# Attention: ScalarE work spread over the heads, projections issued in two consecutive heads

## The diff under test

ScalarE's two-tile normalisations (xhat, xhat2, u, xres) become single-tile calls that are placed in different heads, and the copies of the projections move to later heads; VectorE's low parts move with them. On TensorE `project` becomes `project_q` and `project_k`, and `values` one tile a call, each pair in two consecutive heads. The high and low copies of x2T go from the end of a body to head (0, 1) of the next. GpSimd takes the roots of the two input norms ahead of `add_residual`.

```diff
@@ -319,10 +319,10 @@
                 pool.tensor_tensor(tiles, tiles, beta[:].to_broadcast([P, TB, D]), ALU.add).then_inc(xb_ready, 1)
                 wait(pool, xb_ready, p2 + 1)
                 pool.tensor_tensor(tiles, tiles, u[:], ALU.add).then_inc(x1_ready, 1)
+            if live(2) or live(-2):
+                in_roots(b, live)
             if live(-1):
                 add_residual(b - 1)
-            if live(2) or live(-2):
-                in_roots(b, live)
             if live(-1):
                 after_roots(b - 1)
             if live(1):
@@ -345,11 +345,11 @@
     def _(act):
         act.wait_ge(tiny_set, 2)
 
-        def normalise(dst, src, norm, done):
-
-            for i in range(TB):
-                last = act.activation(dst[:, i, :], src(i), ACT.Identity, bias=shift[:, norm, i:i + 1], scale=rstd[:, norm, i:i + 1])
-            last.then_inc(done, 1)
+        def normalise(dst, src, norm, i, done):
+
+            last = act.activation(dst[:, i, :], src(i), ACT.Identity, bias=shift[:, norm, i:i + 1], scale=rstd[:, norm, i:i + 1])
+            if i == TB - 1:
+                last.then_inc(done, 1)
 
         def exp(b, h, j):
             g = head(b, h, j)
@@ -382,14 +382,34 @@
             wait(act, x2T_full, b + h - 2)
             act.activation(zT[:], pv, ACT.Identity, bias=tiny[:, 0:1]).then_inc(zT_ready, 1)
 
-        def residual(p):
+        def residual(p, i):
 
             wait(act, t_ready, p)
             wait(act, v_ready, cap(p + 2, B))
-            for i in range(TB):
-                tile = col(p * TB + i)
-                last = act.activation(xres[:, i, :], tile_of(x1, p, i), ACT.Identity, bias=shift_x[:, tile], scale=rstd_x[:, tile])
-            last.then_inc(xres_ready, 1)
+            tile = col(p * TB + i)
+            last = act.activation(xres[:, i, :], tile_of(x1, p, i), ACT.Identity, bias=shift_x[:, tile], scale=rstd_x[:, tile])
+            if i == TB - 1:
+                last.then_inc(xres_ready, 1)
+
+        def rows_in(n, roots_of, i):
+
+            wait(act, in_root_done, ROOT_STEPS * (roots_of - FIRST + 1))
+            wait(act, xT_full, n)
+            normalise(xhat, lambda i: tile_of(x1, n, i), X_IN, i, xhat_ready)
+
+        def rows_ffn(m, roots_of, i):
+
+            wait(act, in_root_done, ROOT_STEPS * (roots_of - FIRST + 1))
+            wait(act, x2T_full, m)
+            wait(act, z_full, cap(2 * m + 5, 2 * B))
+            wait(act, lg_full, m)
+            normalise(xhat2, lambda i: tile_of(x1, m, i), FFN_IN, i, xhat2_ready)
+
+        def rows_after(m, i):
+
+            wait(act, after_root_done, ROOT_STEPS * (m + 1))
+            wait(act, x1_ready, m)
+            normalise(u, lambda i: t[:, i, :], AFTER, i, u_ready)
 
         def body(b, live):
             p, p2, p3, n, n2 = b - 1, b - 2, b - 3, b + 1, b + 2
@@ -398,42 +418,42 @@
                     at = (h, j)
                     if live(0):
                         exp(b, h, j)
+                    if at == (0, 0) and live(-2):
+                        rows_after(p2, 1)
+                    if at == (0, 1) and live(-3):
+                        wait(act, x2T_full, p3 + 1)
+                        act.activation(x2T_hi[:, :, col(p3 * S, S)], turn, ACT.Copy).then_inc(x2T_hi_ready, 1)
                     if at == (0, 2) and live(-1):
                         copy_z(p, 1)
-                    if at == (1, 0) and live(1):
-                        keep_v(n)
                     if at == (0, 3) and live(1):
                         turn_high(n)
                     if at == (0, 4) and live(-1):
-                        residual(p)
-                    if at == (0, 5) and live(1):
+                        residual(p, 0)
+                    if at == (0, 5) and live(-1):
+                        residual(p, 1)
+                    if at == (0, 7) and live(1):
                         qk_high(n, 0)
                     if at == (0, 7) and live(-3):
                         wait(act, lgT_full, p3 + 1)
                         wait(act, lg_full, p3)
                         wait(act, z_full, cap(2 * b, 2 * B))
                         act.activation(lgT, back[:, 0, :], ACT.Copy).then_inc(lgT_ready, 1)
+                    if at == (1, 1) and live(2):
+                        rows_in(n2, b, 0)
                     if at == (1, 2) and live(0):
                         copy_z(b, 0)
                     if at == (1, 3) and live(1):
+                        keep_v(n)
+                    if at == (1, 4) and live(2):
+                        rows_in(n2, b, 1)
+                    if at == (1, 6) and live(1):
                         qk_high(n, 1)
-                    if at == (1, 4) and live(-2):
-                        wait(act, in_root_done, ROOT_STEPS * (b - FIRST + 1))
-                        wait(act, x2T_full, p2)
-                        wait(act, z_full, cap(2 * b + 1, 2 * B))
-                        wait(act, lg_full, b - 2)
-                        normalise(xhat2, lambda i: tile_of(x1, p2, i), FFN_IN, xhat2_ready)
-                    if at == (1, 6) and live(-1):
-                        wait(act, after_root_done, ROOT_STEPS * b)
-                        wait(act, x1_ready, p)
-                        normalise(u, lambda i: t[:, i, :], AFTER, u_ready)
-                    if at == (1, 5) and live(2):
-                        wait(act, in_root_done, ROOT_STEPS * (b - FIRST + 1))
-                        wait(act, xT_full, n2)
-                        normalise(xhat, lambda i: tile_of(x1, n2, i), X_IN, xhat_ready)
-            if live(-2):
-                wait(act, x2T_full, p2 + 1)
-                act.activation(x2T_hi[:, :, col(p2 * S, S)], turn, ACT.Copy).then_inc(x2T_hi_ready, 1)
+                    if at == (1, 5) and live(-2):
+                        rows_ffn(p2, b, 0)
+                    if at == (1, 6) and live(-2):
+                        rows_ffn(p2, b, 1)
+                    if at == (1, 7) and live(-1):
+                        rows_after(p, 0)
 
         over_batches(body)
 
@@ -517,11 +537,15 @@
                         minus_max(at)
                     if live(0):
                         keep_turned(b, h, j)
+                    if (h, j) == (0, 1) and live(-3):
+                        batch = col(p3 * S, S)
+                        wait(dve, x2T_hi_ready, p3 + 1)
+                        dve.tensor_tensor(x2T_lo[:, :, batch], turn, x2T_hi[:, :, batch].bitcast(F32), ALU.subtract).then_inc(x2T_lo_ready, 1)
                     if (h, j) == (0, 3) and live(1):
                         turn_low(n)
                     if (h, j) == (0, 4) and live(-1):
                         norm_z(p, 1)
-                    if (h, j) == (0, 5) and live(1):
+                    if (h, j) == (0, 7) and live(1):
                         qk_low(n, 0)
                     if (h, j) == (1, 1) and live(-3):
                         wait(dve, lg_full, p3 + 1)
@@ -534,18 +558,14 @@
                         wait(dve, x_loaded, 16 * (b + 3))
                         wait(dve, in_root_done, ROOT_STEPS * (b - FIRST - 1) + STATS_READ)
                         statistics(X_IN, lambda i: tile_of(x1, b + 2, i), in_stat_done)
-                    if (h, j) == (1, 1) and live(-1):
+                    if (h, j) == (1, 2) and live(-1):
                         wait(dve, t_ready, p + 1)
                         wait(dve, after_root_done, ROOT_STEPS * (p - 1) + STATS_READ)
                         statistics(AFTER, lambda i: t[:, i, :], after_stat_done)
-                    if (h, j) == (1, 3) and live(1):
+                    if (h, j) == (1, 6) and live(1):
                         qk_low(n, 1)
                     if (h, j) == (1, 4) and live(0):
                         norm_z(b, 0)
-            if live(-2):
-                batch = col(p2 * S, S)
-                wait(dve, x2T_hi_ready, p2 + 1)
-                dve.tensor_tensor(x2T_lo[:, :, batch], turn, x2T_hi[:, :, batch].bitcast(F32), ALU.subtract).then_inc(x2T_lo_ready, 1)
 
         over_batches(body)
 
@@ -571,20 +591,23 @@
                     last = pe.transpose(turn[:, c, i * P:(i + 1) * P], src[:, i, c * P:(c + 1) * P], ident[:])
             last.then_inc(full, 1)
 
-        def project(n, h):
-            wait(pe, ctx_ready, n + 1)
+        def project_q(n, h):
             half = slice(h * P, (h + 1) * P)
             three(turn[:, 0, :], [((w_hi["q"][:, c, half], w_lo["q"][:, c, half]), (xT_hi[:, c, :], xT_lo[:, c, :])) for c in range(KC)],
                   [(qk_bias[:], pick[:, h:h + 1].to_broadcast([P, S]))])
+
+        def project_k(n, h):
+            wait(pe, ctx_ready, n + 1)
+            half = slice(h * P, (h + 1) * P)
             three(turn[:, 1, :], [((w_hi["k"][:, c, half], w_lo["k"][:, c, half]), (ctx_hi[:, c, :], ctx_lo[:, c, :])) for c in range(KC)],
                   [(qk_bias[:], pick[:, KC + h:KC + h + 1].to_broadcast([P, S]))]).then_inc(qk_full, 1)
 
-        def values(n):
-            for i in range(TB):
```

(29 more changed lines are left out.)

## The program it belongs to

```python
def layer(x, ctx):
    d = layernorm(x)
    q, k, v = d @ Wq.T + bq, ctx @ Wk.T + bk, ctx @ Wv.T + bv     # 16 heads of 16
    z = softmax(q @ k.T) @ v                                      # no scaling of the scores
    x = x + layernorm(z + d) * gamma + beta
    m = layernorm(x)
    logits = m @ gate.T                                           # 8 experts
    gates = logits * (logits >= kth smallest)
    return x + sum_e gates[e] * (gelu(m @ w1[e].T + b1[e]) @ w2[e].T + b2[e])
```

## The kernel as it stood

| what | value |
|---|---|
| time, median of 3 (lowest to highest) | 1954.05 us (1953.09 to 1955.73) |
| the profiled execution: its time, its span | 1952.72 us, 1950.9 us |
| experts, from about 470 us to the end | 1480 us |
| a steady stretch of attention, 180 to 270 us | TensorE busy 82.64 us, VectorE 84.81, ScalarE 66.74, GpSimd 53.01; granted clock 1.00; DMA share 0.70 |
| VectorE idle between 80 and 440 us, for transposes of probs | 17.9 us in 41 waits |
| ScalarE: exp of a head, two activations | 0.82 us |
| ScalarE: normalisation of two tiles | 1.08 us |
| TensorE: four transposes of probs | 0.66 us |
| the stack of q and k of one unit: first to last DMA issue, landing of one | 2.5 us, 4.8 to 6.4 us |

### Its profile

The page is one execution under the profiler, slowest core; times in us unless marked ns, Lnnn a source line. Parts: engine busy times, 40 slices in busy tenths (PEclk is TensorE's granted clock), DMA queues, the critical chain, the costliest instruction groups (busy, mean ns, idle before and its releaser), DMA issues.

```text
span 1950.9 us, 35312 instructions
## 1 busy us (share of the span) xinstructions
PE 1849.9 (95%) x12939; PEld 1649.1 (85%) x12939; DVE 1149.1 (59%) x2280; ACT 688.0 (35%) x1301; POOL 391.0 (20%) x683
## 2 busy tenths in 40 slices
PE   4999999895899999999999999999999999999998
PEld 3777777773788899999999999999999999999997
DVE  4999999994776654544444444444444445444444
ACT  2777777774222222222222222222222222222222
POOL 4456555655000301101100110011011001100000
PEclk9999999997899999999999999999999999999999
DMA  4776666772000200100010001001000100000000
GB/s 87 94 106 100 99 103 95 102 90 63 4 1 1 87 1 0 43 1 1 0 43 1 1 0 44 1 0 43 1 1 0 43 1 1 0 1 12 22 22 33
DMA packets 75863, 65.65 MB, mean 34 GB/s; under 512 B 38138, under 2 KB 67172, under 8 KB 73700
## 3 DMA queue, kind: packets, MB, share of 16 engines
q1 hardware_dynamic: 75748, 64.13, 18.2%
HBM read 30.46 MB, written 8.39 MB: 20 GB/s over the span
## 4 chain that ended last, share of the span: by engine, by line
PE 73%; DVE 1%; ACT 0%; issue 0%; DVEq 0%; ACTq 0%
PE psum L1008 36%; PE psum L995 36%; DVE stage L951 0%; DVE h_hi L897 0%; ACT h_raw L831 0%; PE psum L1035 0%; DVE h_lo L899 0%; PE psum L1055 0%; DVE w_lo L871 0%; ACT w_hi L823 0%; DVE x L907 0%; PE psum L1045 0%; DVE bit L945 0%; DVE tried L947 0%; DVE accept L941 0%
## 5 line engine op out<-in xcount | busy, mean ns | idle before, releaser
L831 ACT ACTIVATE h_raw<-psum,b 128x512 f32<-128x512 f32 x512 | 351.9, 687 | 1084.7 <-PE psum L995 1084.7
L897 DVE CAST h_hi<-h_raw 128x512 fp32r<-128x512 f32 x512 | 224.0, 437 | 691.9 <-ACT h_raw L831 688.5
L1008 PE MATMUL psum<-w_hi,h_hi 128*128 128x256 f32 x2048 | 575.7, 281 | 2.0 <-DVE h_lo L899 2.0
L1008 PE MATMUL psum<-w_hi,h_lo 128*128 128x256 f32 x2048 | 575.0, 281 | 0.0
L1008 PE MATMUL psum<-w_lo,h_hi 128*128 128x256 f32 x2048 | 574.6, 281 | 0.0
L995 PE MATMUL psum<-x2T_hi,w_hi 128*128 (+1 forms) x1024 | 409.1, 399 | 4.9 <-DVE w_lo L871 4.9
L1008 PEld LDWEIGHTS psum<-w_lo,h_hi 128*128 128x128 f32 x2048 | 390.7, 191 | 19.1
L1008 PEld LDWEIGHTS psum<-w_hi,h_hi 128*128 128x128 f32 x2048 | 384.4, 188 | 26.1 <-DVE h_lo L899 3.2
L995 PE MATMUL psum<-x2T_lo,w_hi 128*128 (+1 forms) x1024 | 404.9, 395 | 0.0
L995 PE MATMUL psum<-x2T_hi,w_lo 128*128 (+1 forms) x1024 | 398.7, 389 | 0.0
L1008 PEld LDWEIGHTS psum<-w_hi,h_lo 128*128 128x128 f32 x2048 | 384.4, 188 | 0.0
(11 more groups left out here) (159 smaller groups left out, 1477.7 us busy)
## 6 DMA issues: line engine op xcount, KB each, us to landing
qk_stk<-qk_hi SPq DMA_DIRECT2D x32, 256.0 KB, 4.7
qk_stk<-qk_hi SPq DMA_DIRECT2D x64, 128.0 KB, 5.9
qk_stk<-qk_lo SPq DMA_DIRECT2D x64, 128.0 KB, 6.2
stage<-in_w1T SPq DMA_DIRECT2D x8, 1024.0 KB, 4.8
stage<-in_w2T SPq DMA_DIRECT2D x8, 1024.0 KB, 6.9
x<-in_x SPq DMA_DIRECT2D x16, 256.0 KB, 2.7
ctx_raw<-in_ctxT SPq DMA_DIRECT2D x16, 256.0 KB, 3.7
z_rows<-z SPq DMA_DIRECT2D x32, 128.0 KB, 3.6
```

Source lines behind the costliest of these rows:

```text
L831: act.activation(h_raw[j % 2][:], h_bank[j % HB], ACT.Gelu_apprx_tanh, bias=b1_now[s][:, j:j + 1]).then_inc(gelu_done, 1)
L897: dve.tensor_copy(h_hi[j % HN][:], h_raw[j % 2][:]).then_inc(h_hi_done, 1)
L1008: last = pe.matmul(y_bank[y][:, c, :], a[j % HN][:, tok], m[s][:, j, :], start=(j == 0 and i == 0 and c % 2 == 0), stop=(j == JC - 1 and i ...
```

## On the chip

New time over old: 1.0151, so slower.

The changed kernel takes 1984.39 us against 1954.87 us: a ratio of 1.0151, 95% interval 1.0131 to 1.0171, so about 30 us more. Of its four executions one took 5125.93 us at a mean granted clock of 0.37; it lifts the median from 1984.00 to 1984.39 us and is left out of the ratio. The profiled execution took 1984.78 us, with a span of 1983.0 us. All of the difference lies in attention: the last xT_lo of the sixteen batches starts at 446.2 us in place of 414.4, which is 31.8 us later, while the first starts at 23.7 us in both.

The account below looks back on a forecast made before the run. It took VectorE to set attention's period, with at most 1.30 us a batch to gain; some 0.6 given back left net 0.6, times some 14 batches, 8 us off 1954: 1946 us, 1937 to 1956 8 times in 10.

Parts of the forecast that it names:

- 1.30 us of waits a batch: Attention: VectorE stands still 0.73 + 0.30 + 0.27 us of a 26.59 us batch for TensorE's transposes of probs; the most to gain.
- The waits behind the block of projections and behind the normalisations: VectorE's waits in attention: 0.73 and 0.30 us behind the v, q and k projections, 0.27 behind ScalarE's normalisations; to be broken up.
- The roots: Input norms' roots, 3.26 us on GpSimd, which ScalarE's normalisation of x after head (1, 1) needs; some 0.6 us given back.
- the later stack of q and k: DMAs stacking q and k for the attention scores: issue 2.5 us, landing about 6, claimed just in time.
- The way to the other side: Attention: late stack adds to the roots' wait, stalls 1.7 us a batch, about 1960 us; slower by over 0.2% given 0.13.
- the path through the roots: To the probsT copy of head (1, 2): roots 3.4, one tile 0.5, exp 0.8, transposes 0.7, about 5.5 us against VectorE's 4.9.

## Looking back

### Why the prediction was wrong

The main cause: the change put the copies of q and k from PSUM, the high part on ScalarE and the low part on VectorE, two heads later for unit 0, the first eight heads of a batch (from place (0, 5) to (0, 7) of the engines' lists), and three heads later for unit 1, the other eight (from (1, 3) to (1, 6)). With that the DMAs that stack them for the scores fell into one loop, two thirds of which is issuing and landing DMAs. Low part of unit 1, stack, score in (0, 5), low part of unit 0, stack, score in (1, 5), low part of unit 1: 9.77 + 6.11 + 9.82 + 2.73 = 28.43 us, against a batch of 26.59 us before. With two of the five DMAs of each stack left out, and every compute instruction in the place that the change gave it, the kernel took 1957.83 us in place of 1984.39, and its steady batches fell from 28.64 us on average to 27.29: 1.35 of the 2.05 us that the change had added to each. With the copies alone one head earlier, which opens the loop with all five DMAs, it took 1969.55 us, and its steady batches 27.93. Both point at the loop; that the rest, 0.7 us a batch with the short stacks, is local waits is read from the trace and not shown by a run.

Point by point:

- That VectorE sets the period, and that the change can take at most its 1.30 us of waits a batch, held as a bound for the kernel before. It said nothing of what would set the period afterwards. After the change VectorE was busy for 80.04 of 90 us where it had been for 84.81.
- The waits behind the block of projections and behind the normalisations were to go. The one at (1, 2) fell from 0.30 to 0.14 us, but the one at (1, 1) grew from 0.73 to 1.22, the one at (1, 6) from 0.27 to 0.59, and (0, 6) got a new one of 1.17. Taking the new wait of TensorE in front of v away, with v one head later, moved VectorE's waits to other heads and left the time at 1983.23 us: in a loop, slack that is won beside it is given back.
- The roots, now on the path, were to give 0.6 us a batch back. ScalarE did stand for them, 2.0 us a batch. But in the batch traced its exp of head (1, 2) was still done at about 228.4 us, and TensorE, behind v, reached the transposes of that head at 229.30. With the first xhat two heads later, and v one head later, the kernel took 1983.47 us against 1983.23 with v later alone, so beside the loop the roots cost nothing. With the copies a head earlier VectorE waited 1.15 us a batch at (1, 2), behind the roots by the trace, about twice what was forecast. With the short stacks it waited less than 0.2 us there, so an open loop alone does not bring the roots onto the path.
- That the later stack of q and k, issued in 2.5 us and landing in about 6, is just in time: this is the step that failed. The prediction put its lateness at nothing and gave no time at which the score is due. The issue took 2.55 us and the landing about 6, as it said; what it lacked is what waits behind the score. For its own reader, VectorE's maximum of that head at 220.44 us, the score of 218.63 to 219.13 us was 1.3 us early. But in TensorE's order it stands ahead of the k projection, the gate product, an attend and the transposes of head (0, 6). From its start to the start of those transposes at 221.59, and their 0.66 us, are 3.6 us, and VectorE stood 1.17 us for them. By that the score was due at about 217.5 us, an estimate from these rows. And the lateness of one stack delays the low part that starts the other, which the prediction does not consider: TensorE's weight loads waited 15.4 us in 24 waits for the stacks, against 0.7 us in 2 before, and the steady batches took 28.64 us on average where the forecast comes to 26.0.
- The way to the other side that it named, that the later stack lands after its score is due and adds to the wait for the roots, had the late stack right. It gave it 1.7 us of waits a batch and 1960 us, as a wait of its own and not as part of a loop; the batch traced after the change had 2.98 us of waits, and the time was 1984.39.
- Its sum slipped besides: the 3.4, 0.5, 0.8 and 0.7 us of the path through the roots are 5.4 and not 5.5, so 0.5 us goes back, and 1.30 less that leaves 0.8 us a batch and not 0.6. Over 14 batches that is 11 us and some 1943 us, farther from what was measured.

The Trainium skill, "Perfetto Trace Analysis", section "Optimization Strategy", advises to find the gaps on the engine that one optimises for, to determine which semaphore it waits for, and to make those dependencies start sooner or complete faster. This case's traces agree for VectorE's wait at (1, 1) as far as the semaphore goes; with that dependency started sooner, by v one head later, the kernel took 1983.23 us in place of 1984.39, and so the gap's own releaser was not enough.

### What to carry to other kernels

When work that feeds a DMA is moved later in an in-order list, close the loop on paper: from the copy, through issue and landing, to the instruction that waits for it, then through everything that stands behind that instruction on its engine, back to the next such copy. The latest time for a waiting instruction can be set by what its engine has queued behind it, and not by the reader of its result. If waits change places under an edit while their sum stays, look for a chain that carries one batch into the next.

### What the runs showed of the hardware

In the changed kernel a stack of five DMAs of 128 to 256 KB takes SyncE from 209.56 to 212.71 us to issue, some 0.63 us each, and the score that needs all five started 6.5 us after the last issue began: 9.8 us from the low part to the score, a third of a batch. A DMA of 128 KB in these stacks lands in 5.7 to 6.2 us (medians from 80 to 440 us); the load of t, also 128 KB, lands in 2.0 us in the same stretch, so the size alone does not set it.

The Trainium skill, "DMA: Bandwidth & Descriptors", section "Anatomy of one DMA — SWDGE (gpsimd) path", fits a DMA on that path by 2.0 us and its bytes over 436 GB/s. By that 128 KB would be an estimated 2.3 us; these go through SyncE's hardware queue, five at a time, and their measured 5.7 to 6.2 us decide here.
